# Sampled-attention sums: another half placed in the second mixture stage, two left for the heads that follow

**Trace summary.** The page is one execution under the profiler, slowest core; times in us unless marked ns, Lnnn a source line. Parts: engine busy times, 40 slices in busy tenths (PEclk is TensorE's granted clock), DMA queues, the critical chain, the costliest instruction groups (busy, mean ns, idle before and its releaser), DMA issues. The chain is left out here.

```text
span 3995.1 us, 39407 instructions
## 1 busy us (share of the span) xinstructions
PE 3472.3 (87%) x13568; PEld 1853.4 (46%) x13568; DVE 2311.7 (58%) x3962; ACT 1343.9 (34%) x1694; POOL 1376.1 (34%) x1381
## 2 busy tenths in 40 slices
PE   8999699999899899959999988998949736796976
PEld 6777433333478633333333337784323213343444
DVE  4442465666453365557888847666857844654542
ACT  2111055555420055513555553102515403241332
POOL 1111000000000000016566660775434777777740
PEclk9999799999999999978999998998979968898987
DMA  6554512221241221134344424425325345222210
GB/s 198 156 160 126 114 32 48 48 43 22 84 148 42 67 86 47 28 84 99 85 100 93 86 53 169 139 85 150 93 68 133 101 114 127 75 56 81 53 49 14
DMA packets 337823, 355.08 MB, mean 89 GB/s; under 512 B 207904, under 2 KB 215008, under 8 KB 337264
## 3 DMA queue, kind: packets, MB, share of 16 engines
q1 hardware_dynamic: 269232, 210.17, 20.0%
q0 software_dynamic: 55168, 136.70, 12.6%
q10 hardware_dynamic: 13248, 5.95, 0.6%
HBM read 255.91 MB, written 96.76 MB: 88 GB/s over the span
## 5 line engine op out<-in xcount | busy, mean ns | idle before, releaser
L518 POOL DMA_INDIRECT smp_rows<-table,smp_idx x1280 | 1295.2, 1012 | 1136.6 <-issue 446.2
L1189 DVE TENSOR_REDUCE cross_mx<-cross_ps_a 128x1 f32<-128x512 f32 x1024 | 659.6, 686 | 293.0 <-PE cross_ps_a L1080 284.1
L1159 ACT ACTIVATE cross_p<-cross_ps_b 128x1024 f32<-128x1024 f32 x512 | 524.3, 1024 | 500.6 <-PE cross_ps_b L1104 497.5
L1090 PE MATMUL cross_ps_o<-cross_p,cross_v 128*33 128x512 f32 x2048 | 540.7, 606 | 0.3
L1080 PE MATMUL cross_ps_a<-cross_kst,cross_qst 96*128 96x512 f32 x1024 | 366.2, 435 | 63.7 <-DVE cross_oT L1244 51.5
L1104 PE MATMUL cross_ps_b<-cross_qst,cross_kst 97*128 97x512 f32 x1024 | 372.8, 445 | 4.8 <-PE cross_ps_o L1090 4.8
L1104 PEld LDWEIGHTS cross_ps_b<-cross_qst,cross_kst 97*128 97x128 f32 x1024 | 155.4, 189 | 386.7 <-issue 384.4
L743 POOL IOTA self_pos_i<- 128x640 int32 x1 | 1.6, 1621 | 943.6 <-POOLq L86 943.6
L1080 PEld LDWEIGHTS cross_ps_a<-cross_kst,cross_qst 96*128 96x128 f32 x1024 | 201.5, 197 | 183.8 <-DVE cross_mx L1189 87.2
L1189 DVE TENSOR_REDUCE self_mx<-self_ps_a 128x1 f32<-128x512 f32 x256 | 164.9, 686 | 105.5 <-PE self_ps_a L1080 103.5
L1159 ACT ACTIVATE self_p<-self_ps_b 128x1024 f32<-128x1024 f32 x128 | 131.1, 1024 | 115.0 <-PE self_ps_b L1104 113.4
(11 more groups left out here) (465 smaller groups left out, 5665.7 us busy)
## 6 DMA issues: line engine op xcount, KB each, us to landing
smp_rows<-table,smp_idx POOLq DMA_INDIRECT x1280
table<-proj_kv POOLq DMA_DIRECT2D x32, 512.0 KB, 8.8
cross_kst<-k_hi SPq DMA_DIRECT2D x64, 256.0 KB, 4.9
moe_raw<-in_L_ffn_W_experts SPq DMA_DIRECT2D x16, 1024.0 KB, 5.7
v<-proj_vo POOLq DMA_DIRECT2D x8, 1056.0 KB, 5.8
cross_v<-v SPq DMA_DIRECT2D x32, 264.0 KB, 6.5
proj_x<-in_ctxT SPq DMA_DIRECT2D x8, 1024.0 KB
k_hi<-proj_kh POOLq DMA_DIRECT2D x8, 1024.0 KB, 4.8
```

The lines of the kernel that those rows point to most:

```text
L518: pool.indirect_dma_start(self.rows[u][:, s, :], None, table, bass.IndirectOffsetOnAxis(self.idx[u][:, s:s + 1], 0)).then_inc(self.gathere ...
L1090: mm = pe.matmul(ps_o[u % 2][64 * i:64 * i + V1, :], v[u][:, s if KT == 1 else 2 * s + i, :], p[s % PR][:, i * HALF:(i + 1) * HALF], start ...
L1159: act.activation(p[s % PR][:, :], ps_b[s % 2][:, :], ACT.Exp, scale=SCALE).then_inc(exp_done[s % 2], 1)
L1189: dve.tensor_reduce(mx[:, a, i:i + 1], ps_a[i][:, :], X, ALU.max).then_inc(a_free[i], 1)
```

**Timings so far.**

| what | value |
|---|---|
| median of 3 runs | 3991.85 us (3989.79 to 3995.35) |
| profiled execution: time / span | 3996.88 us / 3995.1 us |
| TensorE busy (matmul) | 3472.3 us, 87% of the span |
| VectorE busy | 2311.7 us, 58% |
| ScalarE busy | 1343.9 us, 34% |
| GpSimd busy | 1376.1 us, 34% |
| mean granted TensorE clock | 0.921 of full speed |

**Computes.**

```python
x = x + _L0_xattn_ref(_layernorm(x), ctx_1024, ...)     # cross attention
x = x + _L0_ffn_ref(_layernorm(x), ...)                 # self attention + mixture of experts
x = x + _L1_xattn_ref(ctx_1024, ctx_1024, _layernorm(x), mask, ...)
x = x + _L1_ffn_ref(_layernorm(x), ...)

def _L0_ffn_ref(x, ...):
    qkv = x @ W_qkv + b_qkv
    ...                                                 # attn_out: softmax(q k / sqrt(hd)) v
    gate = softmax(x @ W_gate + b_gate)
    combine = ...                                       # weights of the two largest gates
    moe_out = einsum('bsef,bse->bsf', einsum('bsd,edf->bsef', x, W_experts) + b_experts, combine)
    return attn_out + moe_out

def _L1_xattn_ref(...):
    ...                                                 # positions i0, i0 + 1 and weights w0, w1 of each sample
    sk = 0.5 * (w0 * gather(Kh, i0) + w1 * gather(Kh, i0 + 1))
    sv = 0.5 * (w0 * gather(Vh, i0) + w1 * gather(Vh, i0 + 1))
    attn = softmax(einsum('bhqd,bhqkd->bhqk', Qh / sqrt(HD), sk))
    ctx = einsum('bhqk,bhqkd->bhqd', attn, sv)
```

**Modification.** Before, the mixture stage takes the output pieces of half 8 between the residues (`lo`) of the second and third of the four q/k chunks, and halves 9 to 12 whole at later places; 1a takes halves 13 and 14 at four pieces a head and half 15 in its last three heads, 14 pieces of it in the very last one. After, the pieces of half 8 start with the residues of the first q/k chunk, three to a residue, the score pieces of half 9 follow, two to a residue, its output stands whole behind the third chunk, and halves 10 to 13 are summed whole, the first of them from the values on. 1a keeps halves 14 and 15, at four pieces a head, in steps 0, 1, 2, 3 of a head where it was 0, 1, 1, 2. The first 24 gathers of half 14 are issued in the mixture stage, the other 16 in 1a.

```diff
+        weights_at = {name: (n,) for name, n in scores_at.items()}
+        if beside_qk:
+            weights_at["q1"] = (min(output_at.values()),)
...
             def sample(name):
-                if name in scores_at:
-                    smp.weights(act, scores_at[name])
+                for n in weights_at.get(name, ()):
+                    smp.weights(act, n)
...
+            sample("v1")
             split_chunk(act, None, 5)
...
                     dve.sem_inc(lo_done, 1)
-                    if early is not None and i in (1, 2):
-                        for k in range(Samples.SCORED + 2 * ((i - 1) * C + o), Samples.SCORED + 2 * ((i - 1) * C + o + 1)):
-                            if k < Samples.PIECES:
-                                smp.piece(dve, early, k)
+                    for n, k in beside_qk.get((i, o), ()):
+                        smp.piece(dve, n, k)
...
+        def beside_mixture(pool):
+            fetches(pool, 10, 14)
+            smp.fetch(pool, 14, 0, smp.SOON)
+
         def beside_own_a(pool):
-            fetches(pool, 14, 16)
+            smp.fetch(pool, 14, smp.SOON, smp.SS)
+            smp.store(pool, 12)
+            fetches(pool, 15, 16)
             smp.fetch(pool, 16, 0, smp.SOON)
...
-        mixture(1, smp=smp, early=8, scores_at={"start": 8, "k1": 9, "e0_1": 10, "e2_1": 11, "e5_0": 12},
-                output_at={"v1": 9, "e1_1": 10, "e3_1": 11, "e6_0": 12}, beside=lambda pool: fetches(pool, 10, 14))
+        qk_sums = {(i, o): () for i in range(3) for o in range(C)}
+        for k in range(smp.SCORED, smp.PIECES):
+            qk_sums[divmod((k - smp.SCORED) // 3, C)] += ((8, k),)
+        for k in range(smp.SCORED):
+            qk_sums[divmod(C + 1 + k // 2, C)] += ((9, k),)
+        mixture(1, smp=smp, beside_qk=qk_sums, scores_at={"start": 8, "v1": 10, "e0_1": 11, "e3_0": 12, "e5_1": 13},
+                output_at={"q1": 9, "be1": 10, "e1_1": 11, "e4_0": 12, "e6_1": 13}, beside=beside_mixture)
+        own_sums = spread(1, (0, 1, 2, 3), (14, 15))
         own(1, "1a", positions(1, part=0, smp=smp, first=16, groups=(1, TT - 1)), part=0, smp=smp, beside=beside_own_a,
-            **three(1, (0, 1, 1, 2), 13, 13))
+            sums=own_sums[0], weigh=own_sums[1])
```

More of the change, by code:

```diff
@@ L1279, in ffn_moe @@
 def ffn_moe(nc, x_dram, attn, woT, bo, wqkv, bqkv, wg, bg, we, be, ident, ahead,
-            q_hi, q_lo, k_hi, k_lo, v_ones, x_part, batch, smp=None, scores_at=None, output_at=None, early=None, beside=None):
+            q_hi, q_lo, k_hi, k_lo, v_ones, x_part, batch, smp=None, scores_at=None, output_at=None, beside_qk=None, beside=None):
     NG = S // G
@@ L1331, in ffn_moe @@
         hl_out, v_out, x_out = t.sems("hl_out", 4), t.sems("v_out", 4), t.sem("x_out")
-        scores_at, output_at = scores_at or {}, output_at or {}
+        scores_at, output_at, beside_qk = scores_at or {}, output_at or {}, beside_qk or {}
+        weights_at = {name: (n,) for name, n in scores_at.items()}
+        if beside_qk:
+            weights_at["q1"] = (min(output_at.values()),)
         QK = [(0, 0), (0, 1), (1, 0), (1, 1)]
```

**Outcome.** Change in run time: +0.21%.

The changed kernel takes 4001.31 us (median of 14 runs, 3993.62 to 4007.39), the kernel before 3992.99 us (14 runs): ratio 1.0021, 95% interval 1.0013 to 1.0028, so it is slower by about 8 us. The profiled execution after has 4007.06 us and a span of 4005.3 us, 10.2 us more than the span before. Its page tells little: TensorE is busy for 3484.0 us (87%), VectorE 2307.5 (58%), GpSimd 1372.8 (34%), and the mean granted clock is 0.918, all within 0.4% of before.

What follows compares the result with a forecast made beforehand. TensorE was taken to bound both stretches, held up in 1a's heads only where VectorE's sums crowd its row maxima. Mixture stage +4 us and 1a -5 us summed to -1 us: 3991 us, range 3981 to 4001.

Steps and rivals of the forecast that it cites:

- 1a: Heads of 1a: the crowd of sums behind heads 1 to 13 goes, some 4 us back; 1a put at -5 us.
- The gap at the first gate: Mixture stage: twelve pieces, about 9 us, precede VectorE's reading of the logits; gaps swallow 3, TensorE stops some 6 us.
- Half 9's whole output in the q/k phase: Mixture stage: 8.7 us of output before the third weight split, second gate and last k residues, 2 us more.
- Part is given back behind it: Mixture stage, behind half 9's output: VectorE no longer idles 5.07 us; scores instead of output, about 1.6 us shorter.
- I put the stage at +4 us: Whole mixture stage: the 6 and 2 us stalls, less the part given back, make it 4 us longer.
- The strongest way to slower: q/k stalls reach the experts undiminished, step 3 costs 0.3 us a head, half the crowd's time returns: 4002 us; slower 0.23.
- the piece in step 3 of a head: Heads of 1a, slower case: beside two pairs of row maxima it costs 0.3 us in each of 13 heads.
- the crowd's 4 us: 1a between 2890 and 2900: 22 matmuls at clock 0.76, against 36 at 1.00; some 4 us come back, only half if slower.

**Why the prediction was wrong.**

The prediction was 3991 us, no measurable change, with a range of 3981 to 4001; the kernel took 4001.31 us, 0.21% more than before (3992.99 us).

**The main cause.** The rows that VectorE sums come too late for the changed mixture stage. GpSimd's gathers follow each other every 1.386 us, 55 us for the 40 of a half (128 queries by 8 heads), without a pause from the moment when half 8 is summed, and the change asks for the rows of one more half inside the stage and for those of halves 11 and 12 earlier. VectorE stood 13.72, 11.46 and 10.02 us waiting for rows where it had stood for none, and the stage went from 315.6 to 334.7 us. With the forty gathers of half 10 left out and every instruction of the other three engines kept, those waits vanished, the stage took 325.3 us, and the kernel 3990.05 us beside 3991.29 us of the kernel before in the same runs, ratio 1.0001: the kernel's whole loss was gone.

The stage lost its time in two parts. From its output projection to its first expert it took 125.8 us before and 135.9 after; from there to 1a it took 189.8 and 198.8. With the forty gathers left out the second part is back at 189.8 us and the first stays at 135.5; 1a, 7.2 us shorter than before in that trace, covers most of what is left. The first part is held by two delays that end together: VectorE late in the q/k phase (the four chunks of q and k), and the rows of half 10. With the q/k phase mended and all gathers kept (the first pieces of half 8 behind the first gate, half 9's output behind the fourth chunk, half 11's scores one place later) VectorE waited 7.45 us for the rows of half 10, the experts began at 135.6 us, no sooner than without the mending, and the kernel took 4003.17 us. With the same mending and the rows of half 10 not gathered they began at 128.3 us and the kernel took 3985.90 us, ratio 0.9986. So the late rows alone are enough for the whole loss, and the delays in the q/k phase alone are not.

**The gap at the first gate** was forecast at some 6 us, from twelve pieces of up to 0.82 us in front of VectorE's reading of the logits. TensorE's wait there was 6.05 us, 0.43 before. The mechanism and the size were right. But its removal gives nothing while the rows are late, as the mended kernel shows.

**Half 9's whole output in the q/k phase** was forecast at 2 us. TensorE waited 0.70 us for it, and with that output moved behind the fourth chunk the kernel was no faster (4004.19 us).

**The step that failed** was "Part is given back behind it", and with it "I put the stage at +4 us". The give-back was to come from VectorE no longer idling 5.07 us for the stored values and from a half's scores, 1.6 us shorter, in the place of an output. (In full, these would have made the sum 6 + 2 - 5.07 - 1.6, or +1.3 us; the step took +4.) VectorE's wait of 5.07 us went, but a wait of 3.62 us for TensorE took its place, and the scores brought their wait for ScalarE's exponential and weight split along, 3.50 us, which had stood one weight split earlier. On TensorE's side nothing came back: its wait before the experts was 5.07 us after and 4.55 before, and the experts began 10.1 us late. Of these, some 6.5 us had been lost from the first gate's gap to the third chunk, 0.7 us to half 9's output, and some 3 us to a low clock in the second gate and the fourth chunk (0.54 and 0.61 in two windows of 4 us), for which the sum had no term.

And the step took the sums among the experts as free; they cost 9.0 us. VectorE's first wait for rows there stopped TensorE for 4.30 us, and its next 4 us ran at a clock of 0.50. The prediction never asked when the rows arrive. The trace of before had the answer: 160 gathers ran from 2488.28 to 2713.22 without a pause, and VectorE's last instruction of the stage ended at 2718.75, 5.5 us later. There was little room for 24 more, and half 13's rows, the last to be gathered at 2713 in that trace, could not be asked for 41 us before the stage's end, as the change does (VectorE was ready for them at 2691.67, the stage's last instruction on VectorE ended at 2732.84). The stage came out at +19 instead of +4.

**1a** was forecast at -5 us: some 4 us of it from the crowd of sums behind the heads with four pieces each, which had slowed TensorE to 22 matmuls in 10 us. It came out at -4.6 us in the pair of traces, and the step from the end of head 12 to that of head 13 (counted from 0) alone gave 4.91 (14.91 to 10.00 us). In the six other traces with the lighter heads 1a took 251.4 to 255.1 us, against 258.7 and 259.8 us in two traces of the kernel before. This was right.

**The strongest way to slower** named 4002 us, and the time was 4001.31, but that is luck. It let the q/k stops, 6 and 2 us, reach the experts undiminished, and the experts did begin 10.1 us late; but the piece in step 3 of a head, priced there at 0.3 us a head, cost nothing (116.2 and 116.1 us for the same eleven heads), the crowd's 4 us came back whole, and the 9.0 us among the experts were not in it.

What is left open: the mended kernel was not tried with its gathers begun sooner, that is, with half 8 summed before the q/k phase. And the single traces do not add up to the medians: the stage and 1a together are 14.5 us longer in the pair of traces, the spans 10.2 us, the medians 8.3 us. Part of it is scatter of single executions (the changed kernel's lie between 3993.62 and 4007.39 us); how much, no run shows.

**What to carry to other kernels.**

When work is moved forward, list what each moved piece consumes and when that arrives, on the engine that delivers it; an engine with a low busy share (GpSimd, 34%) can still be without a pause in the stage that counts. Price a chain of DMA issues by the distance from one start to the next, not by the duration of one. And when two delays end at the same place, as the q/k phase and the rows of half 10 did here, mending one can show nothing (4003.17 us): shorten the other one alone, then both.

**What the runs showed of the hardware.**

The fourth q/k chunk lost time in the changed kernel though TensorE was never idle. Windows over the end of the second gate's small matmuls and the start of that chunk (us, busy and counts of PE, PEld, DVE, ACT, POOL, then the granted clock, DMA share and GB/s), in the changed kernel and in the mended one:

```profile
2488.00:2492.00 4.00, 4.00 (x30) 3.63 (x28) 1.97 (x6) 0.90 (x3) 2.92 (x4) 1.00 0.91 322
2492.00:2496.00 4.00, 4.00 (x18) 3.71 (x18) 3.86 (x5) 1.81 (x1) 3.25 (x3) 0.54 0.79 250
2496.00:2500.00 4.00, 4.00 (x12) 3.09 (x12) 3.93 (x3) 0.00 (x0) 3.09 (x4) 0.61 0.22 52
2500.00:2504.00 4.00, 4.00 (x18) 3.21 (x18) 3.40 (x5) 0.10 (x1) 3.39 (x4) 1.00 0.13 33
```

```profile
2480.00:2484.00 4.00, 4.00 (x35) 3.92 (x34) 3.78 (x6) 0.69 (x1) 2.88 (x4) 1.00 0.71 241
2484.00:2488.00 4.00, 4.00 (x12) 3.16 (x12) 3.30 (x8) 0.18 (x1) 2.97 (x4) 0.59 0.78 265
2488.00:2492.00 4.00, 4.00 (x18) 3.21 (x18) 0.71 (x1) 1.97 (x2) 3.08 (x4) 0.98 0.69 216
```

The granted clock falls from 1.00, the 2.4 GHz level, to 0.54 and 0.61 in two windows of 4 us in the changed kernel, close to the 1.2 GHz level, at the end of the 32 matmuls of 8 columns of the second gate and behind them, with TensorE busy all the time. In the second of these windows 12 matmuls run, where the first whole one after it has 18, and the fourth chunk's matmuls start over 13.25 us, 11.05 us before. I had put it down to the 6 us gap some 30 us earlier, but the mended kernel has no such gap and falls to 0.59 at the same place. The two traces of the kernel before run the same matmuls and stay at 1.00 there. Why is open.
